# Second scores of an attention step moved behind the first part of its other work

### What is the reference?

```python
qkv = einsum('bsi,oi->bso', x, W_qkv);  Q, K, V = heads(split(qkv));  Q, K = rope(Q), rope(K)
scores = where(causal, einsum('bhqd,bhkd->bhqk', Q, K) / sqrt(64), -inf)
attn = einsum('bhqk,bhkd->bhqd', softmax(scores), V)
x = layernorm(x + einsum('bsi,oi->bso', attn, W_o))
x_dq = clip(round(x / scale), -127, 127) * scale
x = layernorm(x + einsum('bsi,oi->bso', x_dq, ternary_weight - 1.0) + bias)
```

### What was edited?

TensorE's order in a step was: scores of both units, value products, slots. It is now: scores of the first unit; second half of the value products of step s-2; slots up to `CUT[s]`; scores of the second unit; first half of the value products of step s-1; the other slots. `CUT[s]` is the middle of the step's slots, except in a step where a pair of pieces begins (no slots in the first part) or, behind the first three units of an iteration, ends (all slots in the first part). VectorE takes both pieces of a pair, then copies pAS or masks, and then does the statistics of the pieces; before, each piece's statistics followed its take.

```diff
+CUT = []
+for _s in range(NSTEP):
+    _b, _e = min(((b, e) for b, e in JOB if e > M[_s]), default=(0, 0))
+    if M[_s] == _b:
+        CUT.append(M[_s])
+    elif M[_s + 1] == _e and UN[2 * _s][1] > 2:
+        CUT.append(M[_s + 1])
+    else:
+        CUT.append((M[_s] + M[_s + 1] + 1) // 2)
...
             for s in range(NSTEP):
+                r = s - STEP0[UN[2 * s][0]]
+                cut = CUT[s]
                 scores(2 * s)
-                scores(2 * s + 1)
-                r = s - STEP0[UN[2 * s][0]]
-                fill = range(M[s], M[s + 1])
-                if s and r == 0:
-
+                if s and r != 1:
                     turn()
                     av(s - 2, True)
+                for m in range(M[s], cut):
+                    slot(m)
+                scores(2 * s + 1)
+                if s and r != 1:
                     av(s - 1, False)
-                    for m in fill:
-                        slot(m)
+                for m in range(cut, M[s + 1]):
+                    slot(m)
+                if s and r == 0:
+
                     turn()
                     av(s - 1, True)
-                elif r == 1:
-
-                    for m in fill:
-                        slot(m)
+                if r == 1:
+
                     av(s - 1, False)
-                else:
-                    if s:
-                        turn()
-                        av(s - 2, True)
-                        av(s - 1, False)
-                    for m in fill:
-                        slot(m)
...
                 for p in TAKES[s]:
                     if not ON_ACT[p]:
                         take(p)
-                        stats(p)
                 if s in END:
                     copy_av(END.index(s))
                 else:
                     mask(2 * s)
                     mask(2 * s + 1)
+                for p in TAKES[s]:
+                    if not ON_ACT[p]:
+                        stats(p)
```

More of the change, by code:

```diff
@@ L607, in pe_prog @@
             for s in range(NSTEP):
+                r = s - STEP0[UN[2 * s][0]]
+                cut = CUT[s]
                 scores(2 * s)
+                if s and r != 1:
+                    turn()
+                    av(s - 2, True)
+                for m in range(M[s], cut):
+                    slot(m)
                 scores(2 * s + 1)
-                r = s - STEP0[UN[2 * s][0]]
-                fill = range(M[s], M[s + 1])
+                if s and r != 1:
+                    av(s - 1, False)
+                for m in range(cut, M[s + 1]):
+                    slot(m)
                 if s and r == 0:
                     turn()
-                    av(s - 2, True)
+                    av(s - 1, True)
+                if r == 1:
                     av(s - 1, False)
-                    for m in fill:
-                        slot(m)
-                    turn()
-                    av(s - 1, True)
-                elif r == 1:
-                    for m in fill:
-                        slot(m)
-                    av(s - 1, False)
-                else:
-                    if s:
-                        turn()
-                        av(s - 2, True)
-                        av(s - 1, False)
-                    for m in fill:
-                        slot(m)
             turn()
```

### Where does the old version spend its time?

The page is one execution under the profiler, slowest core; times in us unless marked ns, Lnnn a source line. Parts: engine busy times, 40 slices in busy tenths (PEclk is TensorE's granted clock), DMA queues, the critical chain, the costliest instruction groups (busy, mean ns, idle before and its releaser), DMA issues.

```text
span 954.5 us, 22412 instructions; the slowest of 8 cores (943.4 to 954.5 us)
## 1 busy us (share of the span) xinstructions
PE 824.3 (86%) x7192; PEld 437.1 (46%) x7192; DVE 440.8 (46%) x914; ACT 665.4 (70%) x926; POOL 20.6 (2%) x42
## 2 busy tenths in 40 slices
PE   3989999889888988999999988888878888878687
PEld 1355455445544464446644444434434434434333
DVE  2333352564655365523544336444344443542486
ACT  1323333688777788888888878878877868868465
POOL 4001000000000000000000000000000000000000
PEclk9999999999999999999999999989999989999898
DMA  8989684843463238324377366033140440401112
GB/s 135 144 181 233 139 198 121 239 134 120 107 200 90 80 96 244 105 69 142 95 195 187 102 191 241 1 139 120 64 183 2 160 161 23 174 11 45 45 67 89
DMA packets 49744, 121.09 MB, mean 127 GB/s; under 512 B 3939, under 2 KB 34787, under 8 KB 45028
## 3 DMA queue, kind: packets, MB, share of 16 engines
q1 hardware_dynamic: 44164, 98.58, 30.7%
q0 software_dynamic: 5472, 21.07, 14.0%
HBM read 107.16 MB, written 33.55 MB: 147 GB/s over the span
## 4 chain that ended last, share of the span: by engine, by line
PE 55%; issue 14%; ACT 11%; DVE 10%; DMA 7%; POOL 1%; ACTq 0%; DVEq 0%; SPq 0%; POOLq 0%
PE pAS L593 14%; ACT exp_b L731 9%; PE pSC L554 8%; PE pFl L447 6%; PE pFl L487 5%; PE pFl L491 5%; DMA w_v<-wvT 5%; PE pFl L455 3%; PE pFl L443 3%; PE pFl L513 3%; PE pFl L495 3%; DVE y L838 2%; PE pFl L502 2%; DVE attn_n L828 2%; DVE y L844 2%
## 5 line engine op out<-in xcount | busy, mean ns | idle before, releaser
L731 ACT ACTIVATE exp_b<-pSC 128x1024 bf16<-128x1024 f32 (+2 forms) x576 | 514.9, 951 | 132.3 <-PE pSC L554 125.6
L593 PE MATMUL pAS<-exp_b,v_run 64*128 64x512 bf16 (+7 forms) x2560 | 294.4, 345 | 14.5 <-DVE avs L892 8.9
L554 PE MATMUL pSC<-q_run,k_run 64*128 64x512 bf16 (+7 forms) x1280 | 192.1, 348 | 27.3 <-ACT exp_b L731 24.4
L593 PEld LDWEIGHTS pAS<-exp_b,v_run 64*128 64x128 bf16 x2560 | 145.3, 95 | 101.8 <-issue 44.1
L554 PEld LDWEIGHTS pSC<-q_run,k_run 64*128 64x128 bf16 x1280 | 72.6, 95 | 119.4 <-issue 89.3
L487 PE MATMUL pFl<-x_T,w_k 64*128 64x512 bf16 x512 | 72.0, 396 | 16.9 <-DVE attn_n L828 15.0
L914 DVE TENSOR_TENSOR exp_b<-exp_b,maskb 128x128 bf16<-128x128 bf16 x128 | 27.1, 223 | 108.1 <-ACT exp_b L731 107.3
L491 PE MATMUL pFl<-w_v,x_T 64*128 64x512 bf16 x512 | 68.4, 376 | 8.6 <-DVE v_stg L834 4.1
L808 DVE TENSOR_TENSOR rcos<-attn_n,cs_b 128x1024 bf16<-128x1024 bf16 (+1 forms) x64 | 35.7, 558 | 83.3 <-ACT attn_n L653 52.4
L443 PE MATMUL pFl<-x_T,w_k 128*128 128x512 bf16 x256 | 58.1, 387 | 13.5 <-DMA x_T<-x_kvT 11.2
L901 DVE TENSOR_TENSOR attn_n<-avs,recb 64x512 bf16<-64x512 f32 x64 | 43.9, 685 | 53.9 <-ACT recb L678 52.6
(11 more groups left out here) (91 smaller groups left out, 624.2 us busy)
## 6 DMA issues: line engine op xcount, KB each, us to landing
v_scr<-v_stg SPq DMA_DIRECT2D x8, 1536.0 KB, 6.2
v_run<-v_scr SPq DMA_DIRECT2D x8, 1536.0 KB, 8.3
v_run<-v_scr SPq DMA_DIRECT2D x8, 1152.0 KB, 5.8
x_T<-x_kvT POOLq DMA_DIRECT2D x8, 1024.0 KB, 11.1
k_scr<-krot SPq DMA_DIRECT2D x32, 256.0 KB, 5.1
y<-x_own SPq DMA_DIRECT2D x16, 512.0 KB, 7.1
k_run<-k_scr SPq DMA_DIRECT2D x8, 1024.0 KB, 6.1
out<-y SPq DMA_DIRECT2D x16, 512.0 KB, 2.9
```

The lines of the kernel that those rows point to most:

```text
L554: mm = te.matmul(pSC[u % 2][:, e * 512 + off:e * 512 + off + nc_], k_run[bi][r, (t0 + t) * 128:(t0 + t + 1) * 128], q_run[it % 4][r, c0:51 ...
L593: mm = te.matmul(pAS[hh][:, c0:512], v_run[bi][r, w0:w0 + 128], exp_b[u % 6][r, hh * 512 + off:hh * 512 + off + nc_], start=(n == 0 and no ...
L731: sc.activation(exp_b[u % 6][:].rearrange("p (e c) -> p e c", e=2)[:, :, 0:w], pSC[u % 2][:].rearrange("p (e c) -> p e c", e=2)[:, :, 0:w] ...
```

### What were the times without the change?

| | before |
|---|---|
| time, median of 3 runs | 954.39 us (949.74 to 956.51) |
| the profiled execution's own time | 956.14 us |
| its span on the slowest core | 954.5 us |
| TensorE busy (matmul) | 824.3 us, 86% |
| ScalarE busy | 665.4 us, 70% |
| VectorE busy | 440.8 us, 46% |
| 300 to 450 us: TensorE, ScalarE, VectorE busy | 137.4, 124.6, 70.0 us |
| 600 to 750 us: TensorE, ScalarE, VectorE busy | 126.1, 120.2, 65.8 us |
| 850 to 955 us: TensorE, ScalarE, VectorE busy | 78.5, 64.0, 59.4 us |
| granted TensorE clock of that core | 0.971 |

### What did the forecast say?

TensorE and ScalarE were taken to bound attention together, neither full. From 954 us, 40 for the second scores' wait and 8 for the earlier copy were subtracted and 12 of costs added: 918 us, range 892 to 946 us.

### Faster or slower?

New time over old: 0.9735, so faster.

The kernel with the change took 929.86 us in the median, the kernel before, run beside it, 955.33 us. The ratio is 0.9735, with a 95% interval of 0.9681 to 0.9789: 25 us less. The profiled execution took 929.11 us, with a span of 927.6 us on its slowest core (before: 956.14 and 954.5 us).

A forecast was written before the change was run, and what follows sets the result against it.

The forecast's parts named there:

- The copy of the accumulators ahead of the statistics, 8 us: At a head pair's end VectorE copies accumulators before statistics, shortening a 3.16 us stall: 12 us at most, 8 us counted.
- half of 31 ends: Head-pair ends where some 1 us was expected to stay won by the earlier accumulator copy: 12 us at most, 8 counted.
- The wait of the second scores for ScalarE, counted with 40 us: In attention steps, second scores wait until ScalarE has read a score buffer: up to 78 us over 288 steps, 40 counted.
- half of 0.27 us: Share counted of the most a step could win by issuing second scores about half a step later, over 288 steps.
- The 12 us set against it: Cost in attention steps: slots waiting for VectorE stand ahead of second scores, and TensorE switches kinds more often; 12 us together.
- slots that wait for VectorE ahead of the second scores: In attention steps, slots now placed before the second scores may wait for VectorE; part of the 12 us cost.
- more frequent switching between kinds of matmuls: In attention steps TensorE switches more often between kinds of work; part of the 12 us cost.
- The other side: Slots waiting for a late bank hold second scores back and ScalarE starves: about 980 us; slower by over 1%, chance 0.07.
- The feared case, about 980 us: Late banks hold second scores back, losing 1 us or more at 31 ends and some 30 jobs, with nothing won.
- some 61 places: The 31 ends and some 30 jobs where blocked second scores might each lose 1 us or more.

### Why the prediction's direction was right and its shares were not

Numbers of single groups of steps below are sums of step lengths taken from the traces, a step being the distance from its first exponential to the next step's, as the median over the eight cores; they are good to 1 or 2 us.

**The sum.** 918 us was predicted, 929.86 us measured, inside the range of 892 to 946 us. The gain was 25 us, not 36 us, and its main cause is VectorE's new order, not TensorE's, which the prediction put first. VectorE's new order alone took the kernel to 933.14 us, 22.1 us less. TensorE's new order alone took it to 946.66 us, 8.6 us less; on top of VectorE's order it moved the median by a further 3.3 us only, which the noise covers (ratios of 0.9760 and 0.9735, the second with an interval of 0.9681 to 0.9789). VectorE's order on top of TensorE's moved it by 16.8 us (946.66 to 929.86 us), so it is the larger part either way. The prediction had it the other way round: 28 us net for TensorE's order (40 won, 12 lost), 8 us for VectorE's. That the total came out in the range is in part luck: one term was over twice too large, and another of 13.7 us was missing.

**The copy of the accumulators ahead of the statistics, 8 us, came out at its size; the second bank, which the sum left out, brought 13.7 us.** The prediction saw statistics ahead of the copy for which TensorE waits: the stall at an iteration's end fell from 3.16 to 1.14 us with VectorE's order alone and stayed at 3.16 us with TensorE's alone. It did not ask who else waits for work behind the statistics. Two pieces end together in two banks, the old order put 0.69 us of statistics between the two takes, and the next pair's slots (the matmuls of the other work that a step carries) wait for both banks. With only the takes brought together and all else as before the kernel took 941.52 us, 13.7 us less, although the stall for the copy was still 2.77 us. With the copy and the masks put ahead of the statistics too it took 933.14 us, 8.4 us less again, against the 8 us counted. (The way to this number was another: not half of 31 ends, but the nine iterations that begin in the last 132 steps, whose first three steps became 1.0 us shorter each; before step 156 no piece has statistics.)

**The clock, which the prediction did not have at all, is in the 22.1 us.** In the kernel before, the stall is followed by a stretch at half clock. Windows of 6 us, before (us, TensorE busy, weight loads, VectorE, ScalarE, GpSimd, granted clock, DMA share, GB/s):

```profile
699.00:705.00 6.00, 2.26 (x32) 1.39 (x32) 4.66 (x10) 2.83 (x4) 0.00 (x0) 1.00 0.99 371
705.00:711.00 6.00, 5.88 (x40) 2.77 (x42) 1.28 (x2) 4.04 (x7) 0.00 (x0) 0.72 0.36 145
```

and with VectorE's order alone, at the same place:

```profile
694.00:700.00 6.00, 3.65 (x46) 2.34 (x48) 4.90 (x11) 3.74 (x6) 0.00 (x0) 1.00 0.77 289
700.00:706.00 6.00, 5.12 (x46) 2.29 (x42) 1.33 (x2) 5.83 (x10) 0.00 (x0) 1.00 0.75 288
```

TensorE was busy for 2.26 of 6 us in the stall, and the granted clock of the next 6 us was 0.72, a mean of stretches at 2.4 and at 1.2 GHz; four value products behind the stall took 1.04 us where they else take 0.61 us. With 3.65 of 6 us busy the clock stayed at 1.00. By the Trainium skill, "TensorE: Matmul & The Clock Gate", section "HAM oscillation — how this bites in real kernels", a matmul engine that waits too long between groups falls back to half rate and pays for each return; these rows agree in kind. From the start of the iteration's second step to that of its fourth the kernel before took 709.69 - 700.78 = 8.91 us, with VectorE's order alone 702.38 - 696.30 = 6.08 us: 2.83 us less, of which the shorter stall is 2.02 us. The clock can account for the rest: a mean of 0.72 over 6 us takes away up to 0.28 x 6 = 1.7 us of array time.

In the last 132 steps the clock stood at a half for 21.3 us before (mean of the eight cores), for 18.3 us with TensorE's order alone, for 11.5 us with only the takes brought together and for 0.4 us with VectorE's whole order. At most half of that time is lost array time, so by this estimate up to 10.5 of the 23.2 us that VectorE's order took off these steps may be the clock's, and at least 12.7 us are the waits themselves. How much exactly is open, since no run held the clock fixed.

**The wait of the second scores for ScalarE, counted with 40 us, was real, but only 16 us of it could be won.** This is the term that failed. The prediction took half of 0.27 us in each of 288 steps. In the 120 middle steps (from an iteration's fourth to its fourth from last) TensorE's order, put on top of VectorE's, won 288.9 - 275.8 = 13.1 us, 0.11 us each: near the 0.14 us assumed. With the second scores only 0.43 us later (no slots ahead of them), 10.7 of these 13.1 us remained, so the mechanism holds. What failed is that the steps were taken as alike: all but the first three of each iteration, 192 of them, won 16.4 us together, and the 96 first steps won nothing but cost time.

**The 12 us set against it were the right kind and size of cost.** In those 96 first steps the new order cost 11.4 us (249.9 to 261.3), so that 5.0 us net were left of TensorE's order where 28 us were counted. The prediction named slots that wait for VectorE ahead of the second scores. With all slots behind the second scores the kernel took 918.97 us, 11 us less than with the change by the medians and 9 us by the ratios, and the first steps of the iterations were 6.2 us shorter, while the others kept their gain. After a stall for a bank, TensorE with the change served ScalarE one unit and then did 1.7 us of slots; ScalarE waited 1.16 us more. The Trainium skill, "TensorE: Matmul & The Clock Gate", section "Step-by-step: what each phase is for", says that matmuls stay in program order and only weight loads are pulled ahead; the rows agree, as no score matmul passed the slots that stood ahead of it. With TensorE's new order only in the last 132 steps the kernel took 918.99 us, so the cost lies in the first 156 steps, whose iterations are short (3 or 7 steps in the first 72) and full of starts. A part of it is the clock's again: in these 156 steps it stood at a half for 16.2 us with the change and for 9.4 us with the slots undivided, which is up to 3.4 of the 6.1 us between the two there (392.7 and 386.6). The other cost that the prediction named, more frequent switching between kinds of matmuls, does not show where nothing waits: a step of 18 matmuls in six groups took 1.95 us, 0.108 us each.

**The other side.** The feared case, about 980 us, put 1 us or more of blocked scores on each of some 61 places and no gain beside it. What the divided slots cost was 9 to 11 us in all, and VectorE's order alone won twice that.

### What carries over to other kernels?

On an engine that works in order, put first whatever another engine waits for, and work that only updates statistics last; then count every waiter behind it, not only the one whose stall is longest on the page. To hide a wait between two engines, move the waiting operation back by little more than the wait (here 0.43 us for 0.27 us) and put nothing in between that can itself wait. Size such a gain by kinds of steps, since the first steps behind a stall can lose what the steady steps win. And where an order is changed on two engines at once, measure each alone: here a kernel with VectorE's new order and TensorE's new order without the divided slots took 918.97 us, 9 to 11 us less than the change.

### What did the runs show of the hardware that was not expected?

A stall of 3.16 us in front of the value products, in a stretch with TensorE busy for 2.26 of 6 us, was followed by a granted clock of 0.72 over the next 6 us, and matmuls of 1.04 us for four in place of 0.61 us. A stall of 2.77 us, with only the takes brought together, was followed by the same 0.72; with 1.14 us, at 3.65 of 6 us busy, the clock stayed at 1.00. In the last 132 steps the time at half clock fell from 21.3 to 0.4 us with these stalls. That can make shorter waits worth more than their length: removing 2.02 us of stall shortened two steps by 2.83 us. And a denser kernel did not bring the clock down: with TensorE busy for 89% of the span (812.0 us, new order from step 156 on) the mean granted clock was 0.990, against 0.977 at 86% before.

The windows with only the takes brought together:

```profile
695.00:701.00 6.00, 2.46 (x34) 1.60 (x36) 4.87 (x10) 2.89 (x4) 0.00 (x0) 1.00 0.65 212
701.00:707.00 6.00, 6.00 (x42) 2.80 (x40) 0.95 (x2) 4.32 (x7) 0.00 (x0) 0.72 0.64 264
```
